# Shifting the second batch's key scores with whole-array matmuls behind the projections

**Profile.** One profiled execution on the slowest core, in us unless ns is written; L12 is line 12 of the kernel. 1 busy time (PEld: TensorE's weight loads), 2 busy tenths in 40 slices (PEclk: granted clock), 3 DMA queues, 4 the chain that ended last, 5 costly groups with the idle time before them and its releaser, 6 DMA issues.

```text
span 719.0 us, 18146 instructions
## 1 busy us (share of the span) xinstructions
PE 631.2 (88%) x6497; PEld 499.8 (70%) x6497; DVE 457.4 (64%) x682; ACT 303.1 (42%) x427; POOL 341.7 (48%) x409
## 2 busy tenths in 40 slices
PE   5789999988889999987677899999787999998976
PEld 4677777667667677766665677777676777775866
DVE  6467777727677777627634777776276777775354
ACT  3445454522454545413333545454134444544133
POOL 4136566534155666534410556665252465655331
PEclk9999999999999999999889999999999999999988
DMA  5003333230113322320001133323201132222101
GB/s 162 15 25 93 104 99 91 81 106 8 30 31 99 108 66 73 101 83 1 0 4 29 31 96 97 105 75 107 78 1 30 40 108 68 78 66 79 32 1 30
DMA packets 70877, 45.48 MB, mean 63 GB/s; under 512 B 11120, under 2 KB 67440, under 8 KB 70832
## 3 DMA queue, kind: packets, MB, share of 16 engines
q1 hardware_dynamic: 69568, 44.08, 21.6%
q10 hardware_dynamic: 1184, 0.41, 0.2%
q0 software_dynamic: 80, 0.39, 0.2%
HBM read 10.76 MB, written 0.52 MB: 16 GB/s over the span
## 4 chain that ended last, share of the span: by engine, by line
PE 67%; DVE 14%; ACT 6%; issue 6%; SPq 3%; DMA 1%; POOL 1%; DVEq 0%; ACTq 0%; POOLq 0%
PE pv L594 15%; PE score_t L549 12%; PE score L534 7%; PE score_t L567 6%; PE score L638 5%; DVE k_lo L968 5%; ACT k_hi L796 4%; PE pv L480 4%; SPq L304 3%; PE score_t L480 3%; PE score_t L482 3%; PE score_t L481 3%; PE pv L482 2%; PE pv L481 2%; DVE newton L918 2%
## 5 line engine op out<-in xcount | busy, mean ns | idle before, releaser
L407 POOL TENSOR_TENSOR key_sum<-probs_t 128x512 f32<-128x512 f32 x128 | 163.8, 1282 | 190.8 <-ACT probs_t L804 188.1
L975 DVE TENSOR_REDUCE neg_max<-score 128x4 fp32r<-128x1024 f32 x128 | 156.6, 1224 | 80.3 <-PE score L534 80.3
L804 ACT ACTIVATE probs_t<-score_t 128x1024 f32<-128x1024 f32 x128 | 130.0, 1022 | 136.0 <-PE score_t L567 136.0
L983 DVE RECIPROCAL inv_rows<-score 128x256 f32<-128x256 f32 x64 | 112.5, 1758 | 47.9 <-PE score L580 44.9
L594 PE MATMUL pv<-probs_t,v_pair 128*64 128x256 f32 x1024 | 124.9, 386 | 12.5 <-DVE k_lo L968 12.1
L594 PEld LDWEIGHTS pv<-probs_t,v_pair 128*64 128x64 f32 x1024 | 69.8, 137 | 55.5 <-issue 28.0
L417 POOL TENSOR_TENSOR heads_t<-heads_t,inv_wide 128x512 f32 (+1 forms) x64 | 82.2, 1285 | 49.9 <-DMA inv_wide<-inv_rows 38.9
L810 ACT ACTIVATE heads_t<-pv 128x512 f32 (+1 forms) x64 | 38.3, 599 | 128.2 <-PE pv L594 128.2
L567 PE MATMUL score_t<-ident_r,neg_max 64*128 64x128 f32 x1024 | 80.7, 252 | 0.0
L549 PE MATMUL score_t<-q_hi,k_lo 64*128 64x256 f32 x512 | 79.7, 293 | 0.0
L968 DVE SCALAR_TENSOR_TENSOR k_lo<-pv,k_hi 128x512 fp32r<-128x512 f32 x64 | 44.3, 691 | 50.7 <-ACT k_hi L796 50.7
(11 more groups left out here) (101 smaller groups left out, 929.3 us busy)
## 6 DMA issues: line engine op xcount, KB each, us to landing
v_pair<-v_sb SPq DMA_DIRECT2D x64, 256.0 KB, 2.8
inv_wide<-inv_rows SPq DMA_DIRECT2D x512, 32.0 KB, 1.9
wq_raw<-in_wq_dram SPq DMA_DIRECT2D x8, 256.0 KB, 3.1
wo_sb<-in_wo_dram SPq DMA_DIRECT2D x8, 256.0 KB, 3.0
wv_raw<-in_wv_self_dram SPq DMA_DIRECT2D x4, 256.0 KB, 4.0
wk_raw<-in_wk_self_dram SPq DMA_DIRECT2D x4, 256.0 KB, 5.5
w_up_raw<-in_w_up_dram SPq DMA_DIRECT2D x4, 256.0 KB, 2.9
wv_raw<-in_wv_cross_dram SPq DMA_DIRECT2D x4, 192.0 KB, 2.6
```

Of the source, the lines that this page charges most:

```text
L407: pool.tensor_tensor(key_sum[:, b], p[:, :, 0, :], p[:, :, 1, :], ALU.add).then_inc(key_summed, 1)
L804: nc.scalar.activation(probs_t[:, b].rearrange("p h k q -> p (h k q)"), score_t[:, (b % 2) * 1024:(b % 2 + 1) * 1024], ACT.Exp).then_inc(e ...
L975: nc.vector.tensor_reduce(neg_max[:, b, :], score[:].rearrange("p (u k) -> p u k", k=seq), AX.X, ALU.max, negate=True).then_inc(maxed, 1)
L983: nc.vector.reciprocal(inv_rows[:, c, :], bank_from[:, 0:2 * P]).then_inc(inverted, 1)
```

**Timings so far.**

| | before |
|---|---|
| time, median of 3 | 720.68 us (719.7 to 722.18) |
| the profiled execution, its own time | 721.33 us |
| its span in the trace | 719.0 us |
| TensorE matmuls busy | 631.2 us (88%) |
| VectorE busy | 457.4 us (64%) |
| GpSimd busy | 341.7 us (48%) |
| ScalarE busy | 303.1 us (42%) |
| mean granted clock, share of full speed | 0.964 |
| chain that ended last | TensorE 67%, VectorE 14%, ScalarE 6%, issue 6% |
| one visit, from its first plain score at 200.49 us to that of the next at 207.77 us | 7.28 us |
| the reciprocal of that visit on VectorE | 205.73 us, 1.76 us long |

**Computes.**

```python
def _attention(x, cond, wq, wk, wv, wo, bo):      # 16 heads of 64
    q = (x @ wq).reshape(B, Sq, 16, 64)
    k = (cond @ wk).reshape(B, Sk, 16, 64)
    v = (cond @ wv).reshape(B, Sk, 16, 64)
    attn = jnp.einsum("bqhd,bkhd->bhqk", q, k) * 64 ** -0.5
    attn = jax.nn.softmax(attn, axis=-1)
    return jnp.einsum("bhqk,bkhd->bqhd", attn, v).reshape(B, Sq, 1024) @ wo + bo
# a layer
h = layernorm(x, g1, b1); x = attention(h, h, ...) + x
h = layernorm(x, g2, b2); x = attention(h, ctx, ...) + x
h = layernorm(x, g3, b3); a, gate = split(h @ w_ff1 + b_ff1)
x = (a * gelu(gate)) @ w_ff2 + b_ff2 + x
```

**Patch.** The first batch of a visit keeps its two half shifts. The second one gets `shift_whole`: four matmuls with all 128 rows and 256 columns each instead of eight with 64 rows and 128 columns each, issued after the projections. ScalarE takes both of its casts of projections between its two exponentials, where one of them stood before. The sums over the keys go to the first bank of the key scores, whose exponential has then been taken, in place of the bank of the plain scores. So `weigh` waits for that exponential and no longer for the maxima, and the wait for the reciprocal moves from before the first plain scores to before the key scores. The last pair follows suit.

```diff
                 if rows_of_first == 0:
                     pe.wait_ge(maxed, step_n(n, b) + 1)
                 else:
-                    pe.wait_ge(keys_scored, step_n(n, b) + 1)
+                    pe.wait_ge(keys_scored, visit_n(n, b // 2) + 1)
...
+            def shift_whole(n, b):
+
+                pe.wait_ge(maxed, step_n(n, b) + 1)
+                for hh in range(2):
+                    to = score_t_of(b, hh).rearrange("p (k q) -> p k q", q=seq)
+                    for s in range(seq_tiles):
+                        j = hh * seq_tiles + s
+                        m = nc.tensor.matmul(to[:, :, s * P:(s + 1) * P],
+                                             neg_max[:, b, j:j + 1].broadcast_to([P, P]),
+                                             ident_r[:, None, :].broadcast_to([P, seq_tiles, P]),
+                                             start=False, stop=(s == seq_tiles - 1), skip_group_check=True)
+                m.then_inc(shifted, 1)
+
+            def weigh(n, c, behind="projections"):
+
+                to = score_t_bank[0]
                 pe.wait_ge(key_summed, step_n(n, 2 * c + 2))
-                pe.wait_ge(maxed, step_n(n, 2 * c + 6 if scored_after else batches))
+                if behind != "all scores":
+                    pe.wait_ge(exped, step_n(n, 2 * c + 3))
...
             def score_visit(n, c, after, first=False):
 
                 if after is not None:
-                    if not first:
-                        pe.wait_ge(inverted, visit_n(n, c) - 1)
                     score_rows(*after)
+                if not first:
+                    pe.wait_ge(inverted, visit_n(n, c) - 1)
                 pe.wait_ge(qk_lo_out, proj_n(n, 2 * c + 2))
                 if not (first and c == 0):
                     pe.wait_ge(exped, step_n(n, 2 * c))
-                for b in (2 * c, 2 * c + 1):
-                    score_keys(n, b)
-                    shift(n, b, 0)
+                score_keys(n, 2 * c)
+                shift(n, 2 * c, 0)
+                score_keys(n, 2 * c + 1)
                 if after is not None:
                     score_rows(after[0], after[1] + 1)
-                for b in (2 * c, 2 * c + 1):
-                    shift(n, b, 1)
+                shift(n, 2 * c, 1)
...
                 score_visit(n, c, (n, 2) if c == 0 else (n + 1, 0), first)
                 project_visit(kind, n, c, first)
+                shift_whole(n, 2 * c + 1)
                 if not (first and c == 0):
                     weigh(*((n, 0) if c == 1 else (n - 1, 1)))
...
                 score_visit(last, 0, (last, 2))
-                weigh(last - 1, 1, True, False)
+                shift_whole(last, 1)
+                weigh(last - 1, 1, "scores")
                 score_visit(last, 1, None)
-                pe.wait_ge(inverted, visit_n(last, 0))
-                weigh(last, 0, False, False)
+                shift_whole(last, 3)
+                weigh(last, 0, "scores")
...
                 project_out(L, kind, 0, (0, 1))
-                weigh(last, 1, False, False, score_bank[1])
+                weigh(last, 1, "all scores")
                 project_out(L, kind, 0, range(2, pairs))
-                pe.wait_ge(inverted, visit_n(last, 1) + 1)
                 project_out(L, kind, 1, range(0, pairs - 1))
...
                 exponentials(n, b, first)
                 if projects:
                     qk_high(n + 1, 2 * c)
+                    qk_high(n + 1, 2 * c + 1)
                 exponentials(n, b + 1, first)
-                if projects:
-                    qk_high(n + 1, 2 * c + 1)
```

More of the change, by code:

```diff
@@ L571, in shift @@
                 m.then_inc((keys_scored, shifted)[rows_of_first], 1)
-            def weigh(n, c, scored_after=True, projected_before=True, to=score_bank[0]):
+            def shift_whole(n, b):
[11 more added lines that the diff above has]
+                to = score_t_bank[0]
                 pe.wait_ge(key_summed, step_n(n, 2 * c + 2))
-                pe.wait_ge(maxed, step_n(n, 2 * c + 6 if scored_after else batches))
+                if behind != "all scores":
+                    pe.wait_ge(exped, step_n(n, 2 * c + 3))
                 for r in range(2):
@@ L583, in weigh @@
                 m.then_inc(sum_made, 1)
-                if projected_before:
+                if behind == "projections":
                     pe.wait_ge(qk_lo_out, proj_n(n, 2 * c + 7))
                 pe.wait_ge(v_pair_copied[c], (n + 1) * 16)
-                if not projected_before:
+                if behind != "projections":
                     pe.wait_ge(heads_out_done, visit_n(n, c))
@@ L976, in maxima, with invert @@
                                         AX.X, ALU.max, negate=True).then_inc(maxed, 1)
-            def invert(n, c, bank_from=score_bank[0], reused=True):
+            def invert(n, c, reused=True):
                 v = visit_n(n, c)
@@ L982, in invert @@
                     dve.wait_ge(inv_spread[c], n * 128)
-                nc.vector.reciprocal(inv_rows[:, c, :], bank_from[:, 0:2 * P]).then_inc(inverted, 1)
+                nc.vector.reciprocal(inv_rows[:, c, :], score_t_bank[0][:, 0:2 * P]).then_inc(inverted, 1)
             def visit(n, c, projects, weighed=True, scores=True, first=False):
@@ L1021, in attention @@
                 visit(last, 1, False, True, False)
-                invert(last, 1, score_bank[1])
+                invert(last, 1)
             def sum_then_norm(L, stage, then, c):
```

**After the run.** New time over old: 0.9774, so faster.

The changed kernel takes 704.88 us (703.28 to 705.16), beside 720.73 us for the kernel before: a ratio of 0.9774, with a 95% interval of 0.9752 to 0.9796. It is 15.85 us faster. The forecast was 710.5 us, with a range of 706 to 717.5.

A forecast was written before the change was run, and what follows sets the result against it. The prediction took TensorE to set a visit's pace, its only regular wait there being before the product with V. Closing that gains about 11 us, less 1 us for the last pairs: 710.5 us, range 706 to 717.5.

The forecast's parts named there:

- TensorE's work would stay the same: In each visit, 0.5 us of half-array shifts goes and an estimated 0.5 us of whole-array shifts comes, behind the projections.
- The rival: In each of 64 visits, whole-array shifts at 0.26 us each add 0.5 us: 32 us, about 742 us; chance of slower 0.08.
- an earlier exponential brings K's low part earlier: In a visit, ScalarE's first exponential starts some 0.23 us earlier, so the operand of the product with V is ready about 0.23 us earlier.
- the wait of 0.22 us before the product closes: 52 x 0.2 is about 11 us: TensorE's wait for K's low part before the product with V goes in 52 visits, gaining about 11 us.
- take a little back: VectorE's reciprocal, low part of Q and first maxima nearly fill a 7.1 us visit, some 0.1 us spare, and may reduce the gain.
- 1 us off for the last pairs: In four attentions' last pairs, sums wait for an exponential, 2 to 3 us in all, part hidden; 1 us off the gain.
- nobody waits in the loop for the second exponential: In the loop, ScalarE's second exponential starts some 0.5 us later, and nothing waits for it.

**Why the prediction was wrong.**

**The main cause.** The kernel gained 15.85 us, mainly because the change took away two holds that ended within 0.07 us of each other in each visit. One was that of the product with V for the low part of K's projection, which VectorE makes from the high part. The other was that of the next visit's plain scores for the reciprocal, which read the sums from the bank that these scores use. A visit fell from 7.31 to 7.01 us, and 48 such visits make 14.5 of the 16.3 us by which the span fell. Neither part does it alone. The 48 visits took 350.8 us before and 336.3 us with both. With the shifts moved but the sums in the old bank they took 352.8 us, and the kernel 722.46 us. With the sums in the new bank but the shifts and the order on ScalarE as they were they took 348.8 us, and the kernel 715.86 us, beside 721.12 us before.

**Right: TensorE's work would stay the same.** The prediction let 0.5 us of half-array shifts (64 of the array's 128 rows) go and 0.5 us of whole-array ones come. In the traces of one visit the part ahead of the projections shrank from 2.94 to 2.49 us, and the part from there to the sums grew from 1.58 to 2.06 us. The rival, that a whole-array shift costs as much as a projection matmul, did not occur: that would be some 1.0 us for the four, and they added 0.48 us.

**Right: an earlier exponential brings K's low part earlier.** The prediction moved the chain from the first exponential over K's high and low part to the product forward by 0.23 us. The first exponential starts 2.70 us into a visit (246.38 - 243.68), where it started 2.92 us into it (254.64 - 251.72), 0.22 us later. With the whole-array shift ahead of the projections the exponential came early too, but K's projection came late; the wait returned in 52 visits and the time was 721.02 us. So the whole-array shift has to stand behind the projections.

**Wrong, the step that failed: "the wait of 0.22 us before the product closes: 52 x 0.2 is about 11 us".** The term was mis-sized, and it was put down to one chain alone. The prediction took all of the gain from the wait of the product with V. The booked 0.22 us runs from the modelled end of a matmul that the next one overlaps. From start to start the product moved from 0.87 to 0.58 us behind the sums, 0.29 us. Another 0.07 us came from the plain scores behind the product (1.94 to 1.87 us), which waited for the reciprocal. Less 0.03 us of added work, that is 0.33 us in a visit of a cross attention (7.33 to 7.00) and 0.30 us in the mean, half as much again as the 0.2 us that went into the sum. So the visits gave 14.5 us in place of 11.

**Wrong by omission: what held the plain scores.** The prediction saw VectorE as what could "take a little back", with 0.1 us to spare, and gave the new bank (the sums no longer stand where the next plain scores go) no share in the gain. In the kernel before, the reciprocal (1.76 us) ended at 258.81 us and the plain scores that needed its bank started at 259.05. In the visit that the prediction read it was much the same: 205.73 + 1.76 = 207.49, and plain scores at 207.77. No wait was booked for it, only 0.42 us of "issue" on the weight load. Put back beside the moved shifts, that dependence showed as 14.3 us of waits in 52 visits. The 11 us were thus out of reach for the shifts alone. They came only because the bank was changed in the same step, which is luck as far as the prediction goes.

**Right in kind, too small: 1 us off for the last pairs.** The prediction worked out 2 to 3 us of new waits there and took 1 us off, as the earlier exponential would hide a part. The sums wait for exponentials, 4.4 us in 8 places, where they waited 3.7 us for maxima in 4. From the thirteenth to the fifteenth product the four attentions take 48.6 us where they took 46.1. So about 2.4 us were lost, and next to nothing was hidden. To the end of the output projection it was 2.7 us.

**Left out: the start of each attention.** The prediction said that nobody waits in the loop for the second exponential, and had no term for what comes ahead of the loop. From the first key scores to the first product the four attentions became 2.6 us shorter (44.3 to 41.7). With ScalarE's cast of Q's high part ahead of the second exponential, the second visit's plain scores wait 0.2 us for it and no longer 1.4 us, and its key scores wait 0.5 us for that exponential, which they did not before. With the sums in the old bank this stretch took 41.7 us as well, so it is not the bank's. It took 44.5 us with the same order on ScalarE and the whole-array shift ahead of the projections. So it takes the place of the shift too, and what the order is worth by itself was not tried. Another 1.9 us of the span fell in parts whose code is the same, and stay unexplained.

**What the form is worth.** With half-array shifts split around the projections the kernel took 713.95 us and a visit 7.12 us. The whole-array form, which the prediction priced as neutral, thus saves 0.12 us a visit against that split; some 0.10 us of it is the later start behind a projection matmul that uses all rows (0.32 against 0.22 us). All eight half-array shifts behind the projections were not tried.

**What to carry to other kernels.**

Before summing a booked wait over all rounds, look for the second chain that ends at the same round's edge. Take each wait on a shared bank in program order, and compare the end of what it waits for with the start of what waits, even where the trace says only "issue"; here 0.24 us lay between them, as much as in the kernel in which the trace did book that wait. Where two chains end within 0.1 us, price their removal together, and size it by start-to-start distances of the same instructions and not by the idle time that is booked between overlapping matmuls. Look at the first and the last rounds by themselves, as other waits bind there: here the first visits gave 2.6 us and the last pairs cost about as much. Work that nobody waits for belongs behind the work that starts the longest chain, and in the form of the array that its neighbours have.

**What the runs showed of the hardware.**

- A half-array matmul (64 x 128) behind a whole-array one of 512 columns started 0.32 us behind it, and its weights loaded only then, with 0.36 us of idle time on the weight loads. A whole-array one in its place had its weights loaded during the matmul before, and started after 0.22 us.
- Four whole-array shifts of 256 columns cost 0.48 us behind the projections, and eight half-array ones of 128 columns cost 0.45 us ahead of them. In the kernel before, a pair of half-array matmuls on both halves of the rows took 0.11 us to the start of the next pair with 128 columns and 0.12 us with 256, and a whole-array one with 256 columns takes 0.12 us in the changed kernel. So halves of the array working side by side gave their full speed with 256 columns and next to none with 128.
